# The token lists of the two feed-forward fronts: one 128x64 product for each token column, or four 32x16 products in column blocks of TensorE's array

## The chip, the cores and the metric

The kernel runs on one core of one Trainium2 chip. The metric is the device time of the program in microseconds (us), from its first to its last instruction with what lies around them. Lower is better.

## The reference, cut to what matters

A transformer block in the macaron form: feed-forward with 16 experts (half weight), attention followed by a mixture of 8 experts, and the same feed-forward once more. All of it works on 4096 tokens of 256 numbers. The part that the change touches is the choice of tokens in the feed-forward:

```python
scores = sigmoid(h @ gate_w.T)                       # 4096 tokens x 16 experts
cap = math.ceil(T / E * TOP_K)                       # 512
topk_score, topk_ids = lax.top_k(scores.T, cap)      # each expert takes its 512 best tokens
xin = h[topk_ids]                                    # and gathers their rows
...
out = zeros_like(h).at[topk_ids.reshape(-1)].add(flat)
shared = (silu(x @ sh_gate_w.T) * (x @ sh_up_w.T)) @ sh_down_w.T
```

So each expert needs a list of 512 token numbers, and each list is gathered and scattered by.

## The kernel before, in words

`ffn_front` is run twice, once for each feed-forward (its tiles are named f1s and f2s in the profile). It normalises the tokens, scores them, and computes the shared expert in 32 steps, while the lists for the 16 experts are made beside it. Behind it `run_experts` (f1e, f2e) computes the 16 experts. A block of code ends between the two, and all engines meet there.

TensorE's program in `ffn_front` is a loop over steps n = 0 to 33, written out by hand. Step n issues `into(n)` (12 products of 128 weight columns and 512 moving columns, the two inputs of the shared expert), then an extra of that step where there is one, then `down(n - 2)` (12 products with 256 moving columns). The products of the list are such extras: `slots(0, 0)` in step 29, `slots(0, 1)` in step 30, `slots(1, 0)` in step 32 and `slots(1, 1)` in step 33. Steps 32 and 33 have no `into`. TensorE takes its instructions in this order.

How a list is made: each chosen token has a position in its expert's list, from 0 to 511. The position is split into a lane (position mod 32) and a row (position div 32, 16 rows). Tokens lie with 128 of them down the partitions, in 128 columns x for every group of 4 experts (parts f = 0 to 3), 64 of these columns in each half n of the work. `lanes_hot` writes `hot[n][p, f, lane, x]`, which is 1 where token (p, x) of part f has that lane. `rows_hot` and `move` write `moved[n][p, row, f, x]`, which is the token's number where it has that row, and 0 elsewhere. Both are 16-bit floats, and x is innermost with 64 elements, so that neighbouring lanes, or rows and parts, of one x lie 128 bytes or more apart. For each x one matrix product over the 128 partitions, `hot` as weights (4 parts x 32 lanes = 128 columns) and `moved` as moving operand (16 rows x 4 parts = 64 columns), adds to a 128x64 tile of PSUM; over 32 values of x (one half) all tokens are in place. Only the blocks in which the part of the weights is the part of the moving operand mean anything: of the 128x64 result, 4 blocks of 32x16. `place_ids(n)` on VectorE reads just these blocks (16 small instructions, 32x8 each) into the tile `ids`. With 32 values of x in each call, `slots` is 32 products a call, 4 calls a front, 256 products in the kernel.

What waits for it: `place_ids(0)` and SP's load of the first expert weights into `raw` wait for `slots(0, 1)`; `place_ids(1)` waits for `slots(1, 1)`; the last `add_shared(7)` on VectorE comes behind `place_ids(1)` in VectorE's program and also waits for `down(31)`, which TensorE issues behind `slots(1, 1)`. The store of `add_shared(7)` ends the front. GpSimd gathers the first expert's rows as soon as `place_ids(0)` is done.

Elsewhere: attention (`ma_`) has products of 64 rows and 64 weight columns that use a quarter of the array each (lines 1746 and 1794), and the expert mixture (`me_`) makes its lists with the same kind of product in the unchanged form, 128 weight columns and 40 moving columns (line 772).

Of the kernel before, what the change touches and what calls it, by code (L numbers as in the profile page):

```python
# [29 lines left out]
T = N // P  # L30
# [160 lines left out]
def ffn_front(nc, tag, x_in, gate_w, shared_w, expert_w, consts, h_rows, acc_out, ids, first, last):  # L191
# [14 lines left out]
    LANES, R, EG = 32, NT * 4, E // 4  # L206
# [3 lines left out]
    with Scope(nc, tag) as s:  # L210
# [30 lines left out]
        hot = [x_all[:, 8:24].rearrange("p t d -> p (t d)").bitcast(F16).rearrange("p (f l x) -> p f l x", f=4, l=LANES),  # L241
               s.sb("hot", [P, 4, LANES, EG * T // 2], F16)]
        moved = [a.bitcast(F16).rearrange("p (r f x) -> p r f x", r=R, f=4)
                 for a in (raw[:].rearrange("p f w -> p (f w)")[:, 0:4 * GC], x_all[:, 0:8].rearrange("p t d -> p (t d)"))]
# [6 lines left out]
        ps_slots = [ps[:, 0:EG * R * 2].rearrange("p (g r f) -> p g r f", g=EG // 2, r=R) for ps in (ps_count, ps_wide)]  # L251
# [120 lines left out]
        def _(pe):  # L372
# [86 lines left out]
            def slots(n, half):  # L459

                if half == 0:
                    pe.wait_ge(moved_done, n + 1)
                    pe.wait_ge(hot_done, n + 1)
                for x in range(T * half, T * half + T):
                    ins = pe.matmul(ps_slots[n][:, half], hot[n][:, :, :, x].rearrange("p f l -> p (f l)"),
                                    moved[n][:, :, :, x], start=(x == 0), stop=(x % T == T - 1),
                                    skip_group_check=True)
                if half:
                    ins.then_inc(slots_done, 1)

            last = {STEPS: lambda: slots(1, 0), STEPS + 1: lambda: slots(1, 1)}
            extra = {LISTS + 1: [lambda: offset(0)], LISTS + 2: [lambda: offset(1)], LISTS + 3: [turn_positions],
                     LISTS + 9: [lambda: slots(0, 0)], LISTS + 10: [lambda: slots(0, 1)]}
            for g in range(G + 1):
                if g < G:
# [263 lines left out]
class Planes:  # L739


    LANES, RUN, EG = 64, 8, 2
# [1419 lines left out]
```

## Time and profile before

| | |
|---|---|
| median of 3 runs | 2319.76 us (2317.62 to 2321.76) |
| time of the profiled execution | 2310.85 us |
| its span, first to last instruction | 2308.9 us |
| TensorE busy | 2176.6 us (94%) |
| TensorE weight loads busy | 1914.1 us (83%), beside the products |
| VectorE busy | 1668.6 us (72%) |
| ScalarE busy | 898.1 us (39%) |
| GpSimd busy | 877.9 us (38%) |
| mean granted TensorE clock | 0.968 of 2.4 GHz |

PE is TensorE's products, PEld its weight loads, DVE VectorE, ACT ScalarE, POOL GpSimd. Products are pipelined: a busy time or a duration of one product contains time in which the next one runs already, so the pace of a stream is read from the starts. Line numbers are those of the functions printed above.

### The profile page before, as it was taken

The numbers are of one execution on the slowest core, as the hardware profiler recorded it, in microseconds if no ns is written. First come the engines' busy times: TensorE is split into PE (matmuls) and PEld (weight loads), VectorE is DVE, ScalarE is ACT, GpSimd is POOL, SyncE is SP. The second block draws the span as 40 slices with busy tenths as digits, with TensorE's granted clock in tenths as the row PEclk, the third lists the DMA queues.
The fourth block names the chain that finished last, engine by engine and source line by source line (L and its number), as shares of the span: only waits on it lengthen the run. The fifth ranks groups of instructions, "written<-read, shape, count | busy, mean of one in ns | idle before, by whom it ended". The sixth has DMA issues, their size and how long they took to land. (4 is left out here: it accounts for less than half of the span.)

```text
span 2308.9 us, 38978 instructions
## 1 busy us (share of the span) xinstructions
PE 2176.6 (94%) x14172; PEld 1914.1 (83%) x14172; DVE 1668.6 (72%) x3556; ACT 898.1 (39%) x1668; POOL 877.9 (38%) x897
## 2 busy tenths in 40 slices
PE   7998999999999699948999999969998999999998
PEld 5888888888888578837899999967897888888887
DVE  5775777777777489866766666656767777777776
ACT  6222333333333378832333333344223333333332
POOL 4221233333333389932544444343211332332332
PEclk9998999999999799969999999989999999999999
DMA  5003454544544411131443444261013554444542
GB/s 186 28 28 115 121 125 112 146 123 112 147 124 102 133 50 45 47 91 53 91 84 84 82 84 84 49 169 50 28 58 123 133 134 114 135 133 114 136 132 46
DMA packets 154110, 228.04 MB, mean 99 GB/s; under 512 B 33472, under 2 KB 104512, under 8 KB 153920
## 3 DMA queue, kind: packets, MB, share of 16 engines
q1 hardware_dynamic: 103664, 158.35, 21.7%
q0 software_dynamic: 39936, 55.93, 14.1%
q10 hardware_dynamic: 10320, 11.27, 1.5%
q8 instruction: 114, 1.87, 0.3%
q14 instruction: 76, 0.62, 0.1%
HBM read 171.09 MB, written 54.39 MB: 98 GB/s over the span
## 5 line engine op out<-in xcount | busy, mean ns | idle before, releaser
L1260 ACT ACTIVATE me_act_f<-me_in,me_bias 128x512 f32<-128x512 f32 (+1 forms) x192 | 119.3, 621 | 290.7 <-PE me_in L151 288.8
L1260 ACT ACTIVATE f2e_silu<-f2e_in,f2e_bias 128x512 f32<-128x512 f32 (+1 forms) x136 | 90.2, 663 | 341.0 <-PE f2e_in L151 293.1
L1260 ACT ACTIVATE f1e_silu<-f1e_in,f1e_bias 128x512 f32<-128x512 f32 (+1 forms) x136 | 90.3, 664 | 339.9 <-PE f1e_in L151 292.2
L149 PE MATMUL f2e_in<-f2e_xt_hi,f2e_w_hi 128*128 128x512 f32 (+1 forms) x544 | 208.5, 383 | 3.6 <-DVE f2e_xt_lo L1320 2.0
L149 PE MATMUL f1e_in<-f1e_xt_hi,f1e_w_hi 128*128 128x512 f32 (+1 forms) x544 | 208.3, 383 | 3.8 <-DVE f1e_xt_lo L1320 2.0
L151 PE MATMUL f1e_in<-f1e_xt_hi,f1e_w_lo 128*128 128x512 f32 (+1 forms) x544 | 207.7, 382 | 0.0
L151 PE MATMUL f2e_in<-f2e_xt_hi,f2e_w_lo 128*128 128x512 f32 (+1 forms) x544 | 207.6, 382 | 0.0
L150 PE MATMUL f2e_in<-f2e_xt_lo,f2e_w_hi 128*128 128x512 f32 (+1 forms) x544 | 207.2, 381 | 0.0
L150 PE MATMUL f1e_in<-f1e_xt_lo,f1e_w_hi 128*128 128x512 f32 (+1 forms) x544 | 207.1, 381 | 0.0
L149 PE MATMUL me_down<-me_w_hi,me_act_hi 128*128 128x256 f32 x640 | 183.0, 286 | 0.0
L150 PE MATMUL me_down<-me_w_lo,me_act_hi 128*128 128x256 f32 x640 | 179.2, 280 | 0.0
L151 PE MATMUL me_down<-me_w_hi,me_act_lo 128*128 128x256 f32 x640 | 178.9, 280 | 0.0
L1358 DVE SCALAR_TENSOR_TENSOR f2e_act_f<-f2e_in,f2e_bias,f2e_silu 128x512 f32<-128x512 f32 (+1 forms) x136 | 97.8, 719 | 107.1 <-ACT f2e_silu L1260 81.5
L1358 DVE SCALAR_TENSOR_TENSOR f1e_act_f<-f1e_in,f1e_bias,f1e_silu 128x512 f32<-128x512 f32 (+1 forms) x136 | 97.8, 719 | 106.8 <-ACT f1e_silu L1260 81.8
L1361 DVE CAST me_act_hi<-me_act_f 128x512 fp32r<-128x512 f32 (+1 forms) x192 | 74.0, 385 | 121.1 <-ACT me_act_f L1260 113.5
L1095 POOL DMA_INDIRECT after_moe<-me_out,me_sid x78 | 128.4, 1646 | 85.3 <-DVE me_out L1374 63.8
L1095 POOL DMA_INDIRECT out<-f2e_out,f2e_sid x62 | 98.9, 1595 | 146.5 <-DVE f2e_out L1374 132.4
L1095 POOL DMA_INDIRECT after_ffn<-f1e_out,f1e_sid x62 | 98.9, 1596 | 145.8 <-DVE f1e_out L1374 131.8
L149 PE MATMUL f1e_down<-f1e_w_hi,f1e_act_hi 128*128 128x256 f32 x512 | 147.3, 288 | 0.8 <-DVE f1e_act_lo L1362 0.5
L149 PE MATMUL f2e_down<-f2e_w_hi,f2e_act_hi 128*128 128x256 f32 x512 | 147.2, 287 | 0.8 <-DVE f2e_act_lo L1362 0.5
L149 PE MATMUL me_in<-me_xt_hi,me_w_hi 128*128 128x512 f32 (+1 forms) x384 | 138.2, 360 | 7.5 <-DVE me_act_lo L1362 5.6
L150 PE MATMUL f2e_down<-f2e_w_lo,f2e_act_hi 128*128 128x256 f32 x512 | 144.3, 282 | 0.0
(463 smaller groups left out, 6939.4 us busy)
## 6 DMA issues: line engine op xcount, KB each, us to landing
f_raw<-in_ffn_w SPq DMA_DIRECT2D x256, 384.0 KB, 3.3
m_raw<-in_moe_w SPq DMA_DIRECT2D x64, 256.0 KB, 2.8
f1s_x_all<-in_x SPq DMA_DIRECT2D x8, 512.0 KB, 7.7
after_ffn<-f1s_out SPq DMA_DIRECT2D x8, 512.0 KB, 2.9
after_moe<-ma_x_all SPq DMA_DIRECT2D x32, 128.0 KB, 1.7
m_h<-m_h_ring SPq DMA_DIRECT2D x32, 128.0 KB, 1.7
f2s_x_all<-after_moe SPq DMA_DIRECT2D x8, 512.0 KB, 7.1
out<-f2s_out SPq DMA_DIRECT2D x8, 512.0 KB, 2.9
```

The costliest lines, as they stand in the source:

```text
L149: pe.matmul(out, lh, rh, start=first, stop=False, skip_group_check=True)
L150: pe.matmul(out, lh, rl, start=False, stop=False, skip_group_check=True)
L151: return pe.matmul(out, ll, rh, start=False, stop=last, skip_group_check=True)
L1095: pool.indirect_dma_start(out=acc, out_offset=bass.IndirectOffsetOnAxis(ap=sid[:, j:j + 1], axis=0), in_=out_tile(e, b, j), in_offset=None ...
L1260: act.activation(dst[:, st % 2, 0:n], ps_in[st % 2][0][:, 0:n], func, bias=bias[:, b, f:f + 1]).then_inc(silu_done, 1)
L1358: own.step(dve.scalar_tensor_tensor(act_n, ps_in[st % 2][1][:, 0:n], bias[:, b, F_T + f:F_T + f + 1], silu[:, st % 2, 0:n], ALU.add, ALU.m ...
L1361: own.step(dve.tensor_copy(hi_n, act_n))
```

## The change: four products for each token column

Each product over all four parts becomes four products, one for each part f. Each has the 32 weight columns of its part (`hot[n][:, f, :, x]`, 128 bytes apart) and the 16 moving columns of its part (`moved[n][:, :, f, x]`, 512 bytes apart), and writes the 32 partitions of its part in PSUM, 16 values with a step of 4 (`[:, half, :, f]`). The blocks that nobody reads are no longer computed. A product that writes only 32 partitions uses one block of 32 columns of the array. The layout of all tiles, the reader `place_ids` and the order of the steps stay as they are.

```diff
                 for x in range(T * half, T * half + T):
-                    ins = pe.matmul(ps_slots[n][:, half], hot[n][:, :, :, x].rearrange("p f l -> p (f l)"),
-                                    moved[n][:, :, :, x], start=(x == 0), stop=(x % T == T - 1),
-                                    skip_group_check=True)
+                    for f in range(4):
+                        ins = pe.matmul(ps_slots[n][f * LANES:(f + 1) * LANES, half, :, f], hot[n][:, f, :, x],
+                                        moved[n][:, :, f, x], start=(x == 0), stop=(x % T == T - 1), skip_group_check=True)
                 if half:
                     ins.then_inc(slots_done, 1)
```

## Rows read from the trace of the kernel before

**Rows 1.** The page: span, busy time by engine, granted clock in 40 slices

```profile
span 2308.9 us, 38978 instructions
PE 2176.6 (94%) x14172; PEld 1914.1 (83%) x14172; DVE 1668.6 (72%) x3556; ACT 898.1 (39%) x1668; POOL 877.9 (38%) x897
PEclk9998999999999799969999999989999999999999
```

**Rows 2.** Stretches: us, PE, PEld, DVE, ACT, POOL busy (instructions), clock, DMA

```profile
172.34:176.99 4.65, 4.65 (x33) 4.65 (x33) 1.29 (x2) 0.68 (x1) 0.00 (x0) 0.96 0.00 2
176.99:179.70 2.71, 2.71 (x14) 2.71 (x13) 0.00 (x0) 0.00 (x0) 0.00 (x0) 0.50 0.00 0
...
1708.09:1709.57 1.48, 1.48 (x14) 1.48 (x13) 0.00 (x0) 0.00 (x0) 0.00 (x0) 1.00 0.00 0
1712.31:1716.97 4.66, 4.66 (x34) 4.66 (x33) 4.30 (x25) 0.66 (x1) 0.00 (x0) 0.90 0.29 96
1716.97:1719.46 2.49, 2.49 (x13) 2.49 (x12) 0.00 (x0) 0.00 (x0) 0.00 (x0) 0.50 0.45 112
1723.72:1727.23 3.51, 3.51 (x35) 3.51 (x33) 3.21 (x18) 0.21 (x1) 0.00 (x0) 1.00 0.00 0
```

**Rows 3.** Line 465, the list products: duration ns min/median/max, first and last start

```profile
L465 PEld LDWEIGHTS f1s_count<-f_raw,f1s_x_all x64: 161/181/239, 172.3 to 187.1; 128*128 128x128 f16 x64
L465 PE MATMUL f1s_count<-f_raw,f1s_x_all x64: 287/336/397, 172.3 to 187.2; 128*128 128x64 f16 x64
L465 PEld LDWEIGHTS f1s_wide<-f1s_x_all,f1s_hot x64: 164/168/211, 194.3 to 203.9; 128*128 128x128 f16 x64
```

**Rows 4.** PE in order of time, first front: start, us, instructions

```profile
194.29 3.75 PE L465 MATMUL f1s_wide<-f1s_x_all,f1s_hot 128*128 128x64 f16 x32
197.80 0.56 PE L149 MATMUL f1s_down<-f1s_w_hi,f1s_act_hi 128*128 128x256 f32 x1
```

**Rows 5.** Weight loads by shape: busy us, mean ns, idle before

```profile
L150 PEld LDWEIGHTS f1e_down<-f1e_w_lo,f1e_act_hi 128*128 128x128 f32 x512 | 96.4, 188 | 4.0
L1746 PEld LDWEIGHTS ma_state<-ma_v,ma_phi 64*64 64x64 f32 x512 | 10.9, 135 | 2.2 <-DVE ma_phi L1985 1.7 <-issue 0.2
L772 PEld LDWEIGHTS me_turn<-m_moved,m_hot 128*128 128x128 f16 x128 | 10.2, 149 | 11.6 <-issue 8.3 <-DVE m_moved L762 3.2
L404 PEld LDWEIGHTS f1s_count<-f1s_part,f1s_not_same 128*128 128x128 f16 x32 | 3.2, 101 | 0.0
```

**Rows 6.** PE in order of time: attention, one list call of the mixture

```profile
901.65 0.38 PE L1755 MATMUL ma_ps_aq<-ma_ident,ma_phi 128*128 128x128 f32 x2
901.96 0.47 PE L1794 MATMUL ma_ps_nx<-ma_state,ma_qt 64*64 64x68 f32 x16
902.25 0.42 PE L1746 MATMUL ma_state<-ma_v,ma_phi 64*64 64x68 f32 x16
902.59 0.50 PE L1736 MATMUL ma_ps_qk<-ma_bias_rows,ma_pick 128*128 128x512 f32 x1
...
1140.18 2.73 PE L772 MATMUL me_turn<-m_moved,m_hot 128*128 128x40 f16 x32
1142.71 0.36 PE L149 MATMUL me_down<-me_w_hi,me_act_hi 128*128 128x256 f32 x1
```

**Rows 7.** A stretch of 100 us in attention, columns as in rows 2

```profile
880.00:980.00 100.00, 99.63 (x1031) 82.37 (x1031) 90.21 (x245) 82.38 (x235) 92.82 (x129) 1.00 0.13 45
```

**Rows 8.** All engines in order of time, end of the second front

```profile
1732.50 2.79 DVE L696 TENSOR_SCALAR f_ids<-f2s_wide 32x8 uint32<-32x8 f32 x16 [5.14 <-PE f2s_wide L465]
...
1733.60 0.28 PE L151 MATMUL f2s_down<-f2s_w_hi,f2s_act_lo 128*128 128x256 f32 x1
1735.33 1.29 DVE L626 SCALAR_TENSOR_TENSOR f2s_out<-f2s_down,f2s_x_all 128x512 f32<-128x512 f32 x2
```

**Rows 9.** The same, end of the first front

```profile
206.53 0.41 PE L151 MATMUL f1s_down<-f1s_w_hi,f1s_act_lo 128*128 128x256 f32 x1
207.15 1.29 DVE L626 SCALAR_TENSOR_TENSOR f1s_out<-f1s_down,f1s_x_all 128x512 f32<-128x512 f32 x2
```

## The prediction

> **What bounds the kernel now.** I read the page first. TensorE has products in 94% of the span and the next engine 72% [rows 1], so the question is whether TensorE also has the path where the changed line stands. The table of stretches says so: while the list products run, from 172.34 to 176.99 us, TensorE is busy throughout and VectorE for 1.29 of 4.65 us, and the steps behind follow without a gap [rows 2, 4]. Nothing covers a longer or shorter list product, except at the very end of a front (below).
>
> Then the line itself. Its 256 products come in eight bursts of 32. A burst of the first half (n = 0) lasts 4.65 us, or 145 ns for each token column x; one of the second half (n = 1) 3.51 us, or 110 ns [rows 2, 4]. Together 4 x 4.65 + 4 x 3.51 = 32.6 us, 1.4% of the span: all that there is to win by the products themselves.
>
> Last the clock. Behind the first burst the granted clock is 0.50 (1.2 GHz) and the 12 products of a `down` take 2.71 us; with the clock at 1.00 (2.4 GHz) they take 1.48 [rows 2]. The first front shows such a stretch behind each of its four bursts, the second only behind the second burst (rows 2 hold one of either kind). Each costs 2.71 - 1.48 = 1.2 us. What the engine did before each of these falls was a burst.
>
> **What sets 110 ns now.** Not the arithmetic: a product with 256 moving columns follows the last in 117 ns or so (12 in 1.48 us [rows 2], less what the first pays), and here are only 64. I read the loads of weights. A load of 64 float columns takes 135 ns and one of 128 takes 188 [rows 5]: 53 ns for 64 columns, 0.83 ns a column, so 106 ns for 128, over a fixed part that the next load hides. A load of 128 16-bit columns that lie side by side takes 101 ns, the mixture's, 64 bytes apart, 149, and ours, 128 bytes apart, 168 in the second half and 181 in the first [rows 3, 5]. So a 16-bit load has a fast way when the columns are neighbours and loses it with the distance; ours is nearly back at the float load. What costs is then the reading of 128 scattered places for each x, and where the moving operand's 64 places get in the way (the first half, by my reading) 145 instead of 110 ns.
>
> **The change, part by part.**
>
> *Reads.* Four loads of 32 columns read the same 128 places, at the same distance, and four moving operands of 16 columns the same 64. By the float rows a load of 32 columns is 32 x 0.83 = 27 ns, four of them 106 ns one behind the other; by the present pace it is 110/4 = 27 ns too. If the memory side is the limit, it makes no difference whether four blocks load beside one another: the places to be read are as many. I take no change from this term, 0 us. Its lower bound is loads that do run side by side at full speed: then x costs what one load costs, 27 ns, taken as 35 with issue. Its upper bound is that a short load costs what the long one costs, 110 ns, four in a row.
>
> *More instructions.* 256 products and loads become 1024 of each. Four small products have a fixed part four times. Rows 6 show the cheapest case: 16 products of 64x64 with a load each start between 901.96 and 902.25, 18 ns for a pair, so four pairs need 73 ns and fit under 110. The dearest near case is the mixture's list, 32 pairs in 2.53 us, 79 ns a pair, though there the reads set the pace. A fixed part that isn't hidden I price at 4 ns for a pair (the pace of 110 against 106 for the columns): 3 more for each x give 12 ns, 256 x 12 = +3.1 us, which I take; 0 if all of it is hidden, and for the upper end 73 or 316 ns for x as these two rows have it (rival 3).
>
> *Change of form.* Each burst now stands between products on the whole array. In attention the second transposing product starts at about 901.76 and the first quarter product at 901.96, 0.20 us later instead of the usual 0.11; on the way back the last of the 16 starts some 0.29 us after 902.25 and the next whole product 0.05 behind it [rows 6]. I take 0.09 + 0.09 = 0.18 us for a burst, 8 x 0.18 = +1.4 us; between 0.5 and 3.
>
> *Clock.* The new burst does a quarter of the multiplications in the same or a longer time, with a quarter of the columns at once. I see no reason for fewer slow stretches while the burst is as long. The three in the second front that have none could gain one: behind the first and the third burst that is 1.2 us each. Behind the fourth it is free: `place_ids(1)` runs 1732.50 to 1735.29 and `add_shared(7)` starts at 1735.33, while `down(31)` had its last product at 1733.60 [rows 8]. I take one more, +1.2 us; from 0 to 2.4, plus the burst itself if the clock falls inside it.
>
> *What waits.* TensorE's queue behind a burst holds a `down`, then the next `into`; they move by the same amount. VectorE's `place_ids(1)` waits for the last burst, `add_shared(7)` behind it, SP's store behind that, and the next block of code: all are pushed on by the burst's length. In the first front `down(31)` at half clock ends about when `place_ids(1)` does (last product starts 206.53, `add_shared(7)` at 207.15 [rows 9]), so no slack is gained by shortening one alone. SP's loads of `raw` and GpSimd's gather behind the first half have more room than these few us: the rows are wanted only behind the end of the front. The reader's instructions and the DMAs don't change.
>
> *Sum.* 0 + 3.1 + 1.4 + 1.2 = +5.7 us. On the profiled execution's 2310.85 us (its span is 2308.9, 1.95 us lie around it) this gives 2316.6. The median of the runs, 2319.76, is 8.9 us above the profiled one; the sum on it gives 2325.5, rounded up to **2326 us**, +0.27%. About 0.2%, 4.6 us, is what a measurement of this kernel can tell from no change.
>
> **A rule weighed against it.** Rows 3 and 5 have our 16-bit load at 168 to 181 ns, the neighbours' at 101. The Trainium skill, "TensorEngine Tiling (Array Packing)", Feature Incompatibilities, says that column tiling switches Fast Weight Load off. By rule and rows together that costs little here, as the distance of 128 bytes has taken the fast load's gain already; with neighbouring columns it would be a real loss. The same page's Instruction Overhead gives some 60 cycles to each product however few columns it moves, and advises against taking the tiling factor from a small dimension; an estimate from it is 4 x 25 = 100 ns for each x at 2.4 GHz, just under 110, and 200 ns at 1.2 GHz. That is the third case below in a mild form.
>
> **The rivals.**
>
> *1. The reads limit, as above* (chance 0.44). 2319 to 2335, likeliest 2326. For it: the pace follows the distance of the columns, not the count of moving columns.
>
> *2. Column blocks load side by side: faster* (0.25). The mechanism: the slowness at a distance belongs to one load on the whole array, and four blocks with a load each don't share it. For it: in attention four 64x64 products share the array and start 18 ns apart on the mean, though each load lasts 135 ns [rows 5, 6], and by the code two of the four read the same partitions. At 35 ns for x, the first half gains 128 x 110 = 14.1 us, the second 128 x 75 = 9.6; a burst is then 1.1 us, and the slow stretches go too, four that count at 1.2 = 4.8 us; less 1.4 for the change of form: -27.1, 2293 us. At 60 ns it is 10.9 + 6.4 + 4.8 - 1.4 = -20.7, 2299 us. It decides if x falls below about 100 ns. Against it: attention's columns are neighbours, ours are not.
>
> *3. The supply of instructions limits: slower* (0.25). 128 pairs in a burst come in 4 to 5 us; over 100 us of attention TensorE took 2062 records, one in 48 ns, 97 for a pair [rows 7], and no stretch of the trace shows 128 pairs as fast as 30 ns each. It decides once a pair takes more than 110/4 = 28 to 145/4 = 36 ns. At 50 ns for a pair x takes 200: 128 x 55 + 128 x 90 = 18.6 us, with 1.4 and 2.4 for form and clock +22.4, 2342 us. At the mixture's 79 ns x takes 316: 21.9 + 26.4 + 3.8 = +52, 2372 us.
>
> *4. Each short load costs as much as a long one, one behind the other* (0.06). x takes 440 ns at least: 128 x 295 + 128 x 330 = +80 us, 2400 us and more.
>
> **How the numbers follow.** The likeliest case gives 2326 us, its own range 2319 to 2335. The range for 8 in 10 takes in most of rival 2 (from 2294) and of rival 3 (to 2360): 2294 to 2360, leaving out rival 4, the dear end of 3 and a little of 2. Of case 1, 0.18 lies within 0.2% and 0.26 above. So faster 0.25, same 0.18, slower 0.25 + 0.06 + 0.26 = 0.57.
>
> **What the profile after would show.** Reads: bursts of 128 products from start to start 3.5 to 4.1 us in the second half and 4.6 to 5.2 in the first; rival 2 would show 1.1 to 2 us for both, rival 3 the same pace in both halves, above 6 us, and rival 4 14 us. Change of form: the first product behind a burst starts 0.1 us later than the pace inside it gives. Clock: 0.50 behind at least five bursts; rival 2 shows none. Weight loads of 32 columns near 105 ns would say that the cost per column stayed; near 170 that distance costs a short load as much. The prediction is wrong if the first half's pace falls to the second's, which would mean that my reading of the moving operand as the cause of 145 ns was what column blocks cure.

## The result: faster by 0.6%, where slower by 0.3% was forecast

The changed kernel takes 2304.95 us (median of 5 runs, 2299.48 to 2308.65) against 2317.62 us for the kernel before on the same chip: a ratio of 0.994, 95% interval 0.9929 to 0.9951. The forecast was 2326 us. The time lies inside the stated range of 2294 to 2360, but on the other side of the kernel before than the likeliest case had it.

The page after. Span and busy time answer to [rows 1]; the 768 more products and loads are there, and TensorE is busy 13 us less:

```profile
span 2297.6 us, 40514 instructions
PE 2163.7 (94%) x14940; PEld 1900.8 (83%) x14940; DVE 1669.3 (73%) x3556; ACT 899.0 (39%) x1668; POOL 876.4 (38%) x897
PEclk9999999999999799959999999989999999999999
```

Line 466 of the changed kernel, duration in ns as min/median/max, then first and last start, which answers to [rows 3]:

```profile
L466 PEld LDWEIGHTS f1s_count<-f_raw,f1s_x_all x256: 167/230/259, 170.7 to 181.7; 128*32 128x32 f16 x128
L466 PE MATMUL f1s_count<-f_raw,f1s_x_all x256: 216/253/291, 170.7 to 181.8; 128*32 128x16 f16 x128
L466 PEld LDWEIGHTS f1s_wide<-f1s_x_all,f1s_hot x256: 158/202/223, 187.7 to 194.9; 128*32 128x32 f16 x128
```

TensorE in order of time in the first front (start, us with the last product's own time, instructions), against [rows 4]:

```profile
170.72 3.44 PE L466 MATMUL f1s_count<-f_raw,f1s_x_all 128*32 128x16 f16 x128
174.09 0.39 PE L149 MATMUL f1s_down<-f1s_w_hi,f1s_act_hi 128*128 128x256 f32 x1
...
187.71 2.96 PE L466 MATMUL f1s_wide<-f1s_x_all,f1s_hot 128*32 128x16 f16 x128
190.60 0.39 PE L149 MATMUL f1s_down<-f1s_w_hi,f1s_act_hi 128*128 128x256 f32 x1
```

And the same stretches by busy time and clock, against [rows 2]:

```profile
170.72:174.09 3.37, 3.37 (x130) 3.34 (x129) 1.87 (x2) 1.01 (x1) 0.00 (x0) 1.00 0.02 7
174.09:175.61 1.52, 1.52 (x16) 1.52 (x14) 0.00 (x0) 0.00 (x0) 0.00 (x0) 1.00 0.00 0
181.96:183.46 1.50, 1.50 (x15) 1.50 (x13) 1.45 (x11) 0.00 (x0) 0.00 (x0) 1.00 0.34 55
190.60:192.11 1.51, 1.51 (x16) 1.47 (x12) 0.61 (x4) 0.00 (x0) 0.19 (x1) 1.00 0.00 0
```

Two things are to be seen. A burst of the first half takes 3.37 to 3.49 us instead of 4.65, one of the second 2.89 to 2.92 instead of 3.51. And the `down` behind each of the eight runs at 1.00 and takes 1.5 us, where before five of the eight ran at a clock of 0.50 and took up to 2.71. Measured inside a burst, from the first start to the last, a token column x costs 104 ns in the first half (101 in the very first burst) and 87 in the second, against 149 and 111. These two are the prediction's 145 and 110, which were the burst's length divided by 32.

Where the profile's 11.3 us went: the eight bursts, each up to the start of its `down`, take 25.5 us instead of 32.7, -7.2. Ahead of each the last whole product starts 0.09 us earlier than before (0.32 instead of 0.23 us in the first half, 0.21 instead of 0.12 in the second), +0.7. The four slow `down`s that counted (three in the first front, one in the second) gave back 1.2 us or a little less each, -4.7. Sum -11.2. Measured from the first burst's start to the first product of the experts behind the front, the first front went from 38.5 to 31.0 us and the second from 35.6 to 31.2, together -11.9; all else moved by 0.6 us. At the end of the first front the chain is as before, the burst, VectorE's reading of the list, then `add_shared(7)`, against [rows 9]:

```profile
195.24 2.79 DVE L696 TENSOR_SCALAR f_ids<-f1s_wide 32x8 uint32<-32x8 f32 x16 [3.99 <-PE f1s_wide L466]
...
196.51 0.28 PE L151 MATMUL f1s_down<-f1s_w_hi,f1s_act_lo 128*128 128x256 f32 x1
...
198.07 1.29 DVE L626 SCALAR_TENSOR_TENSOR f1s_out<-f1s_down,f1s_x_all 128x512 f32<-128x512 f32 x2
```

### The profile page after: what moved, and what is told of

It reads as the page before. It is cut to its first block and busy times, and to the rows that moved or that the text cites. A ratio compares the mean times of both kernels' runs of the same rounds, so it can differ in the third digit from the quotient of the medians.

```text
span 2297.6 us, 40514 instructions
## 1 busy us (share of the span) xinstructions
PE 2163.7 (94%) x14940; PEld 1900.8 (83%) x14940; DVE 1669.3 (73%) x3556; ACT 899.0 (39%) x1668; POOL 876.4 (38%) x897
```

## The experiments

All ratios are to the kernel before on the same chip.

### One half at a time

```diff
+                if n == 0:
+                    for x in range(T * half, T * half + T):
+                        for f in range(4):
...
+                else:
+                    for x in range(T * half, T * half + T):
+                        ins = pe.matmul(ps_slots[n][:, half], hot[n][:, :, :, x].rearrange("p f l -> p (f l)"),
...
```

In the first kernel `n == 0` has the four blocks, as here, in the other `n == 1`; the other half keeps the whole product.

> Only the first half of each list (n = 0) is done in four column blocks, the second half stays one product of 128 weight and 64 moving columns for each x. Theory S (each half gains by its own shorter burst, and the slow clock behind a burst belongs to that burst): the four first-half bursts take 3.4 us instead of 4.65 (5 us in all), the three slow stretches behind them go (3 x 1.2 us), the second-half bursts stay at 3.5 us and those of the first front keep a slow stretch: 8 to 9 us less than the kernel before, ratio 0.996. Theory M (the gain comes mostly from something else in the run, such as chance in the clock): under 3 us.

> The mirror image: only the second half (n = 1) in four column blocks. Theory S: four bursts of 2.9 us instead of 3.5 (2.5 us in all), of the slow stretches only the one behind the third burst of the first front counts (1.2 us, the fourth is covered by VectorE's reading of the list): 3 to 4 us less, ratio 0.998 to 0.999. Theory M: no difference between the two mirror images.

Measured: the first half alone 0.9948 (0.9935 to 0.9961), the second alone 0.9985 (0.9975 to 0.9996), so 12 and 3.5 us. The first half brings more than its shorter bursts (4 x 1.2 us). In the second kernel's profile the clock falls to 0.50 behind all four whole first-half bursts (behind two of them for a part of the `down`), in the first kernel's behind one of its four. The stretch behind the first burst of the second kernel, columns as in rows 2:

```profile
177.64:179.20 1.56, 1.56 (x10) 1.56 (x9) 0.00 (x0) 0.00 (x0) 0.00 (x0) 0.51 0.00 0
```

Theory S held in kind: each half gains for itself, and slow stretches go with its bursts. Its size for the first half was short. Bursts and three slow stretches make 8.4 of the 12 us; where the rest lies is not shown, as one profile shows one execution.

### Two blocks

```diff
-                    for f in range(4):
-                        ins = pe.matmul(ps_slots[n][f * LANES:(f + 1) * LANES, half, :, f], hot[n][:, f, :, x],
-                                        moved[n][:, :, f, x], ...
+                    for j in range(0, 4, 2):
+                        ins = pe.matmul(ps_slots[n][j * LANES:(j + 2) * LANES, half, :, j:j + 2],
+                                        hot[n][:, j:j + 2, :, x].rearrange("p f l -> p (f l)"),
+                                        moved[n][:, :, j:j + 2, x], ...
```

> Two products for each x instead of four, each with 64 weight and 32 moving columns (two parts together, half of what is computed is not read). Theory R (the reading of 128 scattered weight places for each x sets the pace, however it is cut): the pace for x stays at the 104 ns (first half) and 87 ns (second half) of the four blocks. Theory I (each load and product costs some 22 ns of issue, 4 x 22 = 87): with half the pairs x falls to 45 to 60 ns in both halves, a burst to 1.5 to 1.9 us, and the kernel is 8 us faster than with four blocks. Theory L (a load of 64 columns takes 0.83 ns a column whatever it lies beside, and the two do not overlap): 106 ns, the kernel between the two.

Measured: 1.0019 (1.0010 to 1.0028), slower than before. TensorE in order of time:

```profile
173.29 4.96 PE L466 MATMUL f1s_count<-f_raw,f1s_x_all 128*64 128x32 f16 x64
...
195.84 3.72 PE L466 MATMUL f1s_wide<-f1s_x_all,f1s_hot 128*64 128x32 f16 x64
```

64 pairs take as long as 32 whole products: 143 to 147 and 109 to 111 ns for x. None of the three theories had it so: theory L's 106 is near the second half's 109, but not the first half's 143, and the kernel is slower than before. Issue is out (half the pairs, more time), and so is a pace given by the weights' places alone. The kernel is slower although its pace is not: in its profile the clock is at 0.50 behind all eight bursts, where before it was behind five, and each burst has the fixed parts of a change of form on top.

### Block by block

```diff
-                for x in range(T * half, T * half + T):
-                    for f in range(4):
+                for f in range(4):
+                    for x in range(T * half, T * half + T):
```

> Four blocks as in the change, but with the part as the outer loop: 32 values of x on one column block, then the next block. Same instructions, same reads. Theory I (22 ns of issue for each pair): the pace stays at 22 to 26 ns a pair, the time that of the change. Theory B (the blocks gain because the load of one runs beside the product or load of another): on one block each load waits for the last one of the same block, 27 ns for 32 columns and some for the product, 30 to 45 ns a pair, bursts of 4 to 5.8 us and the gain gone.

Measured: 1.0132 (1.0114 to 1.0149), and the first burst on its own:

```profile
170.78 7.88 PE L466 MATMUL f1s_count<-f_raw,f1s_x_all 128*32 128x16 f16 x128
```

The same 128 pairs take 60 ns each in the first half and 52 in the second, against 26 and 22 when neighbours in the program use different blocks. This is theory B, though it had expected 30 to 45 ns a pair: what the change gains, it gains by work on one block beside work on another.

### The bursts measured apart

```diff
                 if n >= LAG:
                     down(n - LAG)
+            for probe in probes:
+                dense()
+                probe()
```

Behind the last `down` of a front, 21 bursts of 32 x each go into PSUM that nobody reads, each behind 36 products of 512 moving columns.

> The changed kernel with 21 extra bursts at the end of each front (behind the last down), each of 32 token columns x, each behind 36 dense products, writing a part of PSUM that nobody reads; only their paces count, the time of the kernel is some 450 us longer. Known: whole product 110 ns for x, two blocks 109, four blocks 87, four blocks with the part outermost 52 ns a pair. Theory R (scattered reads of SBUF set the pace, 128 of them for the weights of each x): with the 32 weight columns as neighbours four blocks fall well below 87 (to 50 or less), with neighbouring moving columns alone they stay; whole products with neighbours fall to 40 or less. At 16 and 64 bytes between the columns whole and four blocks lie between. Theory I (about 22 ns of issue for each load and product, whatever they read): four blocks stay at 87 with neighbouring weights, with neighbouring moving columns and with both. Theory C (the 104 ns of the first half are the moving operand meeting the weights of the next x on the same places modulo 128 bytes): weights of the first half with the moving operand of the second, which lie in one tile, give 148 ns whole and 104 in four blocks, and the whole product stays at 110 for the second half with its moving columns as neighbours. Against C: 110 and 87 there.

The bursts of the first front in order of time. The shape behind each is the weights' block, then rows x moving columns; the order is that of the table below:

```profile
208.10 3.75 PE L525 MATMUL f1s_up<-f1s_x_all,f1s_hot 128*128 128x64 f16 x32
219.95 4.24 PE L525 MATMUL f1s_up<-f1s_x_all,f1s_hot 128*64 128x32 f16 x64
234.09 2.97 PE L525 MATMUL f1s_up<-f1s_x_all,f1s_hot 128*32 128x16 f16 x128
...
261.89 4.90 PE L525 MATMUL f1s_up<-f1s_x_all 128*128 128x64 f16 x32
277.63 3.56 PE L525 MATMUL f1s_up<-f1s_x_all 128*32 128x16 f16 x128
289.43 3.03 PE L525 MATMUL f1s_up<-f1s_x_all,f1s_hot 128*128 128x64 f16 x32
300.67 3.00 PE L525 MATMUL f1s_up<-f1s_x_all,f1s_hot 128*32 128x16 f16 x128
311.89 3.69 PE L525 MATMUL f1s_up<-f1s_x_all,f1s_hot 128*128 128x64 f16 x32
323.72 2.21 PE L525 MATMUL f1s_up<-f1s_x_all,f1s_hot 128*64 128x32 f16 x64
334.23 1.43 PE L525 MATMUL f1s_up<-f1s_x_all,f1s_hot 128*32 128x16 f16 x128
...
355.73 1.11 PE L525 MATMUL f1s_up<-f1s_x_all,f1s_hot 128*128 128x64 f16 x32
365.05 1.19 PE L525 MATMUL f1s_up<-f1s_x_all,f1s_hot 128*32 128x16 f16 x128
```

Each row holds the last product's own 0.2 to 0.3 us; without it and divided by the 31 (63, 127) steps from start to start, in ns for x:

| weights, moving columns | whole | two blocks | four blocks |
|---|---|---|---|
| scattered, scattered | 111 | 114 to 125 | 87 |
| scattered, scattered, on the same places modulo 128 bytes | 149 | | 104 |
| scattered, neighbours | 90 | | 88 |
| neighbours, scattered | 110 | 62 | 38 |
| neighbours, neighbours | 29.5 | | 32 |

Scattered is 128 bytes apart for the weights. The row "on the same places" takes both operands from one tile, so that by the code they stand at the same offset within 128 bytes. The second front repeats every number of the table within 1.5 ns, but for the two blocks. Read by columns the table answers the question. For a whole product 64 scattered moving columns cost 110 ns, 1.7 ns each, whether the weights are scattered or not, and 128 scattered weight columns cost 90; the two overlap, so 111. With 16 scattered moving columns instead of 64 the whole product takes 89: the moving operand was the limit, and the weights are next. In four blocks the moving streams run beside one another, so that 110 becomes 38; but the weights still cost 87, and that is what is left. The burst with 16 moving columns, and the one with four blocks, neighbouring weights and one block after another:

```profile
387.37 3.01 PE L525 MATMUL f1s_up<-f1s_x_all,f1s_hot 128*128 128x16 f16 x32
343.95 3.54 PE L525 MATMUL f1s_up<-f1s_x_all,f1s_hot 128*32 128x16 f16 x128
```

The second takes 26.4 ns a pair, against 9.6 with the blocks in turn. That would fit 1.65 ns for a moving column, and as well a fixed cost of two pairs in a row on one block; no burst tells the two apart.

Theory I fell: with both near, a pair in four blocks takes 8.0 ns, 128 of them in a row. Theory R held for four blocks, not for the whole product. Theory C held for the clash, whole and in four blocks (149 and 104). Its further claim, that a whole product of the second half stays at 110 with neighbouring moving columns, fell: it takes 90. With the PSUM columns side by side instead of 4 apart, x takes 87 as well. Weights 16 and 64 bytes apart give 62 to 63 and 59 to 61 in four blocks, and 117 to 118 and 111 whole.

### The first half's tile moved by 64 bytes

```diff
-                 for a in (raw[:].rearrange("p f w -> p (f w)")[:, 0:4 * GC], ...
+                 for a in (raw[:].rearrange("p f w -> p (f w)")[:, 16:4 * GC + 16], ...
```

> The change, with the tile moved[0] of the first half 64 bytes further on in raw. Theory C (104 ns instead of 87 in the first half because weights and moving operand of one x lie on the same places modulo 128 bytes): first-half bursts fall from 3.3 to 2.8 us, 4 x 0.5 = 2 us less than the change, ratio to the kernel before 0.993. Against C: bursts and time as in the change, 0.994.

> The kernel before, one product for each x, with the same move of moved[0] by 64 bytes and nothing else. Theory C: first-half bursts fall from 4.6 to 3.5 us, 4.5 us in all, ratio 0.998. Theory K (a slow stretch of the clock stands behind a burst of 3.5 us or longer by chance of its phase, and behind every one of 4.6 us more often): of the slow stretches at most one or two more go, ratio 0.997 to 0.998. If the change gained by the shorter bursts alone, this kernel should have more than half of its gain in the first half, that is more than 6 us. Against C: no difference.

Measured: with four blocks 0.994 (0.9924 to 0.9956), with whole products 0.9962 (0.9949 to 0.9975). The whole-product kernel's first burst, 4.90 us before:

```profile
172.62 3.75 PE L465 MATMUL f1s_count<-f_raw,f1s_x_all 128*128 128x64 f16 x32
```

So 64 bytes take the first half's pace from 149 to 111 ns, and in four blocks from 104 to 87 (bursts of 2.72 to 2.78 us in all eight). Theory C holds. The 2 us that this should give the changed kernel are below what the interval can tell. On the kernel before, one slice's offset gave about six tenths of what the whole change gave (0.0038 of 0.006, either with an interval of some 0.001). Its shorter bursts are 4 x 1.15 = 4.6 of those 8.8 us; its profile still has the clock at 0.50 behind several bursts and doesn't show the rest.

### Both operands as neighbours

```diff
-            ...rearrange("p (f l x) -> p f l x", f=4, l=LANES), s.sb("hot", [P, 4, LANES, EG * T // 2], F16)]
+            ...rearrange("p (x f l) -> p x f l", f=4, l=LANES), s.sb("hot", [P, EG * T // 2, 4, LANES], F16)]
-        moved = [a.bitcast(F16).rearrange("p (r f x) -> p r f x", r=R, f=4)
+        moved = [a.bitcast(F16).rearrange("p (x r f) -> p x r f", r=R, f=4)
```

> One whole product for each x, as before, but hot and moved are laid out with the lanes, and the rows and parts, of one x side by side; VectorE then writes them with a step. By the bursts measured apart (29.5 ns for x with both near, 111 with both scattered) each burst falls to 1.0 us: 25 us less than before for TensorE, and no slow stretch behind a burst. VectorE's writes of hot and moved (now 0.14 us and 1.2 us each) lose their fast mode if the step costs it: up to twice as long, 16 small writes 4.6 us instead of 2.3, four times a front. Theory P (TensorE has the path and VectorE room): ratio 0.987 to 0.989. Theory V (VectorE's longer writes come before activate in its queue, and take the path): 0.995 to 1.002.

Measured: 1.0365 (1.0351 to 1.0380). TensorE got what was promised in the first half, 32 products in 0.91 us from first start to last, and in the second 1.0 to 1.6 us, where the clock was down to 0.50 in part. But VectorE's writes (its groups, busy us and mean ns, the kernel before first) took more than four times as long, 966 ns instead of 226 and 9.7 us instead of 1.4:

```profile
200.50 1.11 PE L465 MATMUL f1s_count<-f_raw,f1s_x_all 128*128 128x64 f16 x32
```

```profile
L676 DVE TENSOR_TENSOR f_raw<-f1s_h,f1s_token 128x2048 f16<-128x2048 f16 x2 | 2.7, 1404 | 0.0
L686 DVE TENSOR_SCALAR f1s_x_all<-f1s_lane 128x256 f16<-128x256 f16 x32 | 4.5, 226 | 0.0
...
L676 DVE TENSOR_TENSOR f_raw<-f1s_h,f1s_token 128x2048 f16<-128x2048 f16 x2 | 19.0, 9692 | 0.0
L686 DVE TENSOR_SCALAR f1s_x_all<-f1s_lane 128x256 f16<-128x256 f16 x32 | 18.9, 966 | 0.0
```

Theory V held in its direction, far beyond its size.

### Groups of 8 and of 4 values of x

```diff
-               s.sb("hot", [P, 4, LANES, EG * T // 2], F16)]
+               s.sb("hot", [P, EG * T // 16, 4, LANES, 8], F16)]
-                ins = dve.tensor_scalar(hot[n][:, :, i, :], lane[:, :, n * XP:(n + 1) * XP], ...
+                ins = dve.tensor_scalar(hot[n][:, :, :, i, :].rearrange("p b f e -> p f b e"),
+                                        lane[:, :, n * XP:(n + 1) * XP].rearrange("p f (b e) -> p f b e", e=8), ...
-                        ... hot[n][:, f, :, x]
+                        ... hot[n][:, x // 8, f, :, x % 8]
```

> The change with hot laid out in groups of 8 values of x, so that neighbouring lanes of one x lie 16 bytes apart instead of 128; VectorE writes runs of 16 bytes. By the bursts measured apart four blocks take 63 ns for x at 16 bytes instead of 87 at 128: second-half bursts 2.0 us instead of 2.8, first-half ones 2.0 to 2.6 instead of 3.3; 5 to 8 us less than the change if VectorE's writes stay as fast, ratio 0.991. If the short runs slow VectorE down, no gain over the change.

> The kernel before, one whole product for each x, with hot laid out in groups of 8 values of x (16 bytes between neighbouring lanes instead of 128). My prediction's reading of the kernel before (the distance of the weight columns sets 110 ns, the moving operand only adds 40 in the first half): second-half bursts fall from 3.5 us to 2.5 or less. Theory V (64 scattered moving columns, 1.7 ns each, set 110 ns, and the weights lie hidden below it at 90): second-half bursts stay at 3.4 to 3.7 us, first-half ones between 3.4 and 4.6, ratio 0.997 to 1.000.

> The change with hot in groups of 4 values of x: 8 bytes between neighbouring lanes, written in runs of 8 bytes. Theory W (in four blocks the reading of the weights sets the pace: 87 ns at 128 bytes, 63 at 16 bytes, 38 with neighbours): x falls to 45 to 55 ns, bursts to 1.4 to 1.8 us, 3 us less than with groups of 8, ratio 0.990, as long as VectorE's writes stay at 0.22 us. If runs of 8 bytes drop VectorE's fast mode (0.97 us a write, as with single elements) the time goes above 1.01.

Measured: four blocks with groups of 8 0.9913 (0.9899 to 0.9927), whole products with groups of 8 0.9977 (0.9967 to 0.9987), four blocks with groups of 4 0.9896 (0.9878 to 0.9913). A first burst of each, in this order (of the whole products also one of the second half):

```profile
170.50 2.19 PE L467 MATMUL f1s_count<-f_raw,f1s_x_all 128*32 128x16 f16 x128
```

```profile
170.62 3.95 PE L466 MATMUL f1s_count<-f_raw,f1s_x_all 128*128 128x64 f16 x32
...
189.49 3.94 PE L466 MATMUL f1s_wide<-f1s_x_all,f1s_hot 128*128 128x64 f16 x32
```

```profile
172.81 1.50 PE L467 MATMUL f1s_count<-f_raw,f1s_x_all 128*32 128x16 f16 x128
...
188.83 0.42 PE L467 MATMUL f1s_wide<-f1s_x_all,f1s_hot 128*32 128x16 f16 x22
189.86 1.61 PE L467 MATMUL f1s_wide<-f1s_x_all,f1s_hot 128*32 128x16 f16 x106 [0.62 <-issue]
```

This is the test of my reading of the kernel before, in its place. Whole products with weights 16 bytes apart take 118 ns for x in both halves: nearer weights bring the second half nothing (111 before), and the first half, 149 before, is left with nothing of its own above the second. In four blocks the same layout takes x from 87 to 63, and groups of 4 take it to 41. VectorE's writes stay at 217 to 243 ns. In the last kernel each front's fourth burst is broken, here after 22 products by 0.62 us that the profile calls issue. The other three run at 10 ns a pair without a break, as a burst measured apart did at 8 ns; the cause is open.

### The mixture's lists too

```diff
-            ins = pe.matmul(slots, self.hot[:, :, :, t].rearrange("p f l -> p (f l)"), self.moved[:, t // self.RUN, :, t % self.RUN],
+            for b in range(4):
+                f, l0 = b // 2, b % 2 * 32
+                ins = pe.matmul(slots[b * 32:(b + 1) * 32, :, f], self.hot[:, f, t // 8, l0:l0 + 32, t % 8],
+                                self.moved[:, t // self.RUN, f::self.EG, t % self.RUN],
```

> As the kernel with groups of 4, and the lists of the expert mixture too in four blocks (32 weight and 20 moving columns each) with their hot tile in groups of 8 values of x. Their four bursts of 32 whole products take 80 ns for x now, 10 us in all. At 55 to 63 ns for x they give back 2 to 3 us; the wait of the first for VectorE does not change. Ratio 0.001 below that of the kernel with groups of 4. If the mixture's 80 ns was not on the path: no difference.

Measured: 0.9871 (0.9851 to 0.9891), 2288.64 us, the fastest of all. One list call takes 2.15 us up to the next product, 2.53 in the kernel with the mixture unchanged:

```profile
1091.34 2.22 PE L779 MATMUL me_turn<-m_moved,m_hot 128*32 128x20 f16 x128 [1.86 <-DVE m_moved L765]
1093.49 0.38 PE L149 MATMUL me_down<-me_w_hi,me_act_hi 128*128 128x256 f32 x1
```

That is 67 ns for x, not the 55 to 63 expected, and accounts for 4 x 0.4 = 1.5 us; the intervals of the last two kernels overlap, so more isn't claimed.

## Why the prediction was wrong

*What bounds the kernel now* was right: TensorE has the path at the bursts, and every us of theirs arrived at the end of the front.

*What sets 110 ns now* is the first step that failed. I read the loads of weights, because their duration grew with the distance of the columns [rows 3, 5], and put the moving operand down as what adds 40 ns in the first half. The bursts apart show the reverse: the moving columns alone set 110 (neighbouring weights don't lower it), the scattered weights alone 90. The durations of loads did grow with distance, but they were hidden; a duration under another stream that takes longer says nothing of the pace. The changed kernel shows it too: its loads of 32 columns last 230 and 202 ns (median), longer than the 181 and 168 of the loads of 128 columns [rows 3], and yet x became cheaper. The extra 40 ns were a clash of the two, and that part I had in the right place.

*Reads* rested on that step. "The places to be read are as many" is right for the weights, 90 whole and 87 in four blocks. It is wrong for the moving operand, whose four parts of 16 columns run side by side, 38 ns for 64 columns instead of 110. The term I set at 0 measures about -8.1 us, from the first start of each burst to its last (4 x 1.3 + 4 x 0.7).

*More instructions* at +3.1 us is 0: pairs on different blocks start 8 ns apart at best, so 1024 of them hide under the reads. Rival 3 is out with it. The Trainium skill, "TensorEngine Tiling (Array Packing)", Instruction Overhead, gives each product some 60 cycles, which by my estimate from it makes x 100 ns at least at 2.4 GHz; the trace has 87 in place and 32 with both operands near, so the rule doesn't hold for products on different blocks. The prediction also called column blocks a real loss where the columns are neighbours. The bursts apart have 32 ns in four blocks against 29.5 whole there, and with neighbouring weights alone 38 against 110, a gain.

*Change of form* at +1.4 us: +0.09 us ahead of a burst and +0.12 behind it (0.144 to 0.174 us from the last product's start instead of 0.045): 1.7 us, inside its bounds.

*Clock* at +1.2 us measures -4.7 in the profile, and is the second step that failed. I argued that a burst of the same length is followed by as many slow stretches; the burst didn't keep its length. Over the profiles of these kernels the clock stood at 0.50 behind 7 of 8 of the whole bursts of the first half, 10 of 16 whole bursts at the pace of 111, 2 of 12 in four blocks at 104 and none of 20 in four blocks at 87 (in some for a part of the `down` only). The longer the burst, the more often; whether its length alone decides isn't shown. One execution of each kernel stands behind this, so the clock's share in the median is known less well than that of the bursts. Five of the eight bursts before had a slow stretch behind them, so quicker bursts had up to four that count to win back, and slower ones two to add: the term goes with the sign of the bursts' own.

*Rival 2* named the mechanism, load and product of different blocks side by side, but at 35 to 60 ns for x and 2293 to 2299 us: it held for the moving operand and not for the weights, as its own objection had it (attention's columns are neighbours, ours aren't). The measured time lies between rival 2 and the likeliest case, where I had no case; it fell inside the stated range because that took in both.

## What to carry to other kernels

Before pricing a product by its weights or by its moving columns, find which of the two streams sets the pace: shorten one at a time and look at the starts, not at the durations. Column blocks paid here where small products on four different blocks stood next to each other and the moving columns were scattered; on one block after another they lost, and two blocks brought nothing. Look at the layout first: here weight columns 16 bytes apart instead of 128 took the ratio from the change's 0.994 to 0.9913, 8 bytes apart to 0.9896, and an offset of 64 bytes with whole products reached 0.9962 with no change of form.

## What the runs showed of the hardware beside that

- A scattered 16-bit moving column costs 1.7 ns, a scattered weight column 0.7 ns, at 128 bytes; with both near, 128 weight and 64 moving columns take 29.5 ns.
- With all columns 128 bytes apart, weights and moving operand at the same offset within 128 bytes clash: 149 instead of 111 ns, gone after a move by 64 bytes. Other offsets weren't tried.
- Scattered weights and scattered moving columns overlap in whole products (90 and 110 give 111). On one 32-column block after another a pair costs 52 ns with both scattered and 26 with neighbouring weights; whether the two add there isn't shown, as scattered weights with neighbouring moving columns weren't measured in that order. Two 64-column blocks with both scattered give no gain at all (109 in place). Why is open.
- The pace of a scattered burst didn't follow TensorE's clock: the whole first-half burst took 4.65 us at a mean clock of 0.96 and 4.66 at 0.90 [rows 2], and the block-by-block burst measured apart 6.63 us at 0.73 and at 0.95. With both operands near it did: 32 products took 0.91 us at 1.00 and 1.62 at 0.50. The two stretches measured apart, columns as in rows 2:

```profile
245.38:252.01 6.63, 6.63 (x129) 6.63 (x128) 0.00 (x0) 0.00 (x0) 0.00 (x0) 0.73 0.01 2
2030.95:2037.58 6.63, 6.63 (x128) 6.63 (x128) 0.00 (x0) 0.00 (x0) 0.00 (x0) 0.95 0.01 2
```

- VectorE writes 256 single 16-bit elements with a step in 966 ns where runs of 4 or 8 of them take 217 to 243.
